# Placing of maxima pairs, a modulation product and the exponential table around the start of attention

**Profiler page.** The page is one execution under the profiler, slowest core; times in us unless marked ns, Lnnn a source line. Parts: engine busy times, 40 slices in busy tenths (PEclk is TensorE's granted clock), DMA queues, the critical chain, the costliest instruction groups (busy, mean ns, idle before and its releaser), DMA issues.

```text
span 1848.0 us, 35259 instructions
## 1 busy us (share of the span) xinstructions
PE 1809.8 (98%) x13132; PEld 818.5 (44%) x13133; DVE 1496.0 (81%) x2717; ACT 1484.2 (80%) x1940; POOL 352.1 (19%) x437
## 2 busy tenths in 40 slices
PE   9999999999999999999999999999998999999997
PEld 5533333333333333333333333333325566699996
DVE  6788999999999999999999999999934522254553
ACT  5549999999999999999999999999996511244442
POOL 5645111020000000000000100001000077223332
PEclk8999999999999999999999999999999999999998
DMA  6332122221111111111212111122114723322221
GB/s 222 132 104 78 52 84 68 81 87 46 48 59 41 41 44 44 54 49 47 89 40 87 56 51 48 41 69 73 34 53 151 313 96 120 117 71 74 71 71 48
DMA packets 81127, 145.81 MB, mean 79 GB/s; under 512 B 12546, under 2 KB 47362, under 8 KB 80980
## 3 DMA queue, kind: packets, MB, share of 16 engines
q1 hardware_dynamic: 72108, 118.40, 19.3%
q0 software_dynamic: 7936, 24.01, 3.8%
q10 hardware_dynamic: 936, 1.44, 0.3%
HBM read 92.94 MB, written 50.61 MB: 78 GB/s over the span
## 4 chain that ended last, share of the span: by engine, by line
PE 50%; DVE 40%; ACT 4%; DMA 3%; issue 1%; SPq 1%; POOL 1%; ACTq 0%; POOLq 0%; DVEq 0%
DVE mx L1169 29%; PE ps L1122 10%; DVE mx L1180 9%; PE ps L1860 8%; PE ps L1111 7%; PE ps L1064 6%; PE ps L1410 6%; PE ps L1883 4%; PE ps L1746 3%; ACT prob L1234 3%; PE ps L689 2%; DMA k_high<-qk_parts 2%; PE ps L706 1%; DMA n_rows<-n 1%; SPq L944 1%
## 5 line engine op out<-in xcount | busy, mean ns | idle before, releaser
L1169 DVE TENSOR_REDUCE mx<-ps 128x1 f32<-128x512 f32 x1558 | 986.7, 684 | 20.6 <-PE ps L1064 12.8
L1234 ACT ACTIVATE prob<-ps 128x1024 f32<-128x1024 f32 x1024 | 993.9, 1024 | 5.8 <-PE ps L1111 4.8
L1064 PE MATMUL ps<-k_high,q_high 64*128 64x512 bf16 x2048 | 577.7, 382 | 6.5 <-DVE mx L1169 3.7
L1122 PE MATMUL ps<-prob,vs 128*32 128x512 f32 x4096 | 546.4, 605 | 0.7 <-ACT prob L1234 0.7
L1111 PE MATMUL ps<-q_high,k_high 64*128 64x512 bf16 x2048 | 490.8, 376 | 3.6 <-ACT prob L1234 1.8
L1111 PE MATMUL ps<-q_low,k_low 34*128 34x512 bf16 x2048 | 491.0, 377 | 0.0
L1064 PEld LDWEIGHTS ps<-k_high,q_high 64*128 64x128 bf16 x2048 | 143.4, 93 | 561.0 <-DVE mx L1169 439.8
L1180 DVE TENSOR_REDUCE mx<-unit_sb 128x1 f32<-128x512 f32 x490 | 330.7, 675 | 0.0
L1215 ACT COPY unit_sb<-ps 128x512 f32<-128x512 f32 x490 | 288.1, 588 | 8.6 <-PE ps L1064 8.4
L1111 PEld LDWEIGHTS ps<-q_low,k_low 34*128 34x128 bf16 x2048 | 143.5, 94 | 117.1 <-issue 0.3
L1263 POOL CAST mb<-turned_sb 16x128 bf16<-16x128 f32 x32 | 9.0, 281 | 850.5 <-ACT turned_sb L1222 833.2
(11 more groups left out here) (164 smaller groups left out, 1464.6 us busy)
## 6 DMA issues: line engine op xcount, KB each, us to landing
k_high<-qk_parts SPq DMA_DIRECT2D x126, 128.0 KB
qk_parts<-parts SPq DMA_DIRECT2D x32, 384.0 KB, 3.3
k_low<-qk_parts SPq DMA_DIRECT2D x128, 64.0 KB
head_out<-head_out_sb SPq DMA_DIRECT2D x32, 256.0 KB, 10.8
q_high<-qk_parts SPq DMA_DIRECT2D x126, 64.0 KB
sorted_in<-zero_row POOLq DMA_DIRECT2D x13, 390.0 KB, 6.8
xs<-sorted_in SPq DMA_DIRECT2D x39, 130.0 KB
q_low<-qk_parts SPq DMA_DIRECT2D x64, 64.0 KB
```

The lines of the kernel that those rows point to most:

```text
L1064: pe.matmul(ps[:, ring.bank((n, m, u)), :], q_high[p][mine, t * P:(t + 1) * P], k_high[p][mine, c * CH:(c + 1) * CH], start=True, stop=Tru ...
L1122: mm = pe.matmul(ps[32 * j:32 * j + 32, 7, :], vs[buf(h)][:, kt, :], prob[:, kt % 2, j * CH:(j + 1) * CH], start=(kt == 0), stop=(kt == KT ...
L1169: dve.tensor_reduce(mx[n % 2][:, at, c:c + 1], ps[:, ring.bank(what), :], AX.X, ALU.max).then_inc(s_ring, 1)
L1234: act.activation(prob[:, kt % 2, :].rearrange("p (u c n) -> p u c n", u=2, c=2)[:, :, half, :], ps[:, 2 * half:2 * half + 2, :], ACT.Exp). ...
```

**Timings so far.**

| what | us |
|---|---|
| time, median of 3 (lowest, highest) | 1850.56 (1846.8, 1853.37) |
| the profiled execution's own time | 1850.2 |
| its span | 1848.0 |
| PE busy / DVE busy / ACT busy / POOL busy | 1809.8 / 1496.0 / 1484.2 / 352.1 |
| mean granted TensorE clock, share of full | 0.992 |

**Reference program.**

```python
mod = (silu(c) @ wmod).reshape(2, 6, 1, -1)            # modulation of both batches
sa, ca, ga, sb, cb, gb = (mod[:, i] for i in range(6)) # ga, gb: magnitude at least 0.25
h = layernorm(x) * (1 + ca) + sa
Q, K, V = (h @ W.T + b + 2 * (h @ A.T @ B.T) for q, k, v)   # 16 heads of 16
attn = softmax(Q @ K.T / 4)                            # 2 x 16 heads, 2048 x 2048 each
x = x + ga * lora_linear_o(attn @ V)
h = layernorm(x) * (1 + cb) + sb
logits = h @ gate_w.T                                  # 8 experts, the best one is taken
out = x + gb * (swiglu_shared(h) + swiglu_expert[argmax](h * sigmoid(max(logits))))
```

**Change tried.** In chunks 4 to 7 one pair of maxima goes between the two columns of V's product instead of behind it, and VectorE adds V's bias one pair later. In the last chunk the fourth modulation product goes ahead of V's second half, and two pairs of head 1 go behind the first scores of head 0. ScalarE's dummy exponential, which loads the table, stands behind the copy of the third modulation product. The wait for the last Q bank, the wait for the last V, and ScalarE's wait for the last remainder stand later, one by one where they are needed, and the two buffers of `prob` are exchanged. SyncE sends head 0's maxima rows before the stores of the last chunk.

```diff
@@ -669,8 +669,8 @@
             store(CPB + 2, 0, 1)
             stack_low(sp, (0, 1), 1)
             store(CPB + 2, 2, 3)
+            maxima(sp, (0, 0))
             store(NCH - 1, 0, 1)
-            maxima(sp, (0, 0))
             store(NCH - 1, 2, 3)
 
         def project_tensor(pe):
@@ -698,9 +698,11 @@
                                    wmod[:, k, (c % 2 + 1) * 512:(c % 2 + 2) * 512], start=(k == 0), stop=(k == 1))
                 mm.then_inc(s_mrow, 1)
 
-            def v(g, half):
+            def v(g, half, pair=None):
                 pe.wait_ge(s_vbank_free, 2 * g + half + 1)
                 for c in range(2):
+                    if c and pair is not None:
+                        pair_beside(pair)
                     t = 2 * half + c
                     for k in range(HALF):
                         mm = pe.matmul(ps[:, 7, c * D:(c + 1) * D], hT[g % CPB][:, k, t * P:(t + 1) * P],
@@ -730,8 +732,7 @@
                     pair_beside(m + 1)
                     qk(g, 2 * i + 1, m + 2)
                     pair_beside(m + 3)
-                    v(g, i)
-                    pair_beside(m + 4)
+                    v(g, i, m + 4)
                     if i == 0:
                         pair_beside(m + 5)
             g, m = NCH - 1, PER_CHUNK * (NCH - 1 - CPB)
@@ -744,18 +745,15 @@
             modulation(0)
             pair_beside(m + 2)
             qk(g, 1, m + 3)
-            v(g, 0)
-            pair_beside(m + 4)
+            v(g, 0, m + 4)
             modulation(1)
             pair_beside(m + 5)
             qk(g, 2, m + 6)
             modulation(2)
             pair_beside(m + 7)
             qk(g, 3, m + 8)
+            modulation(3)
             v(g, 1)
-            pair_beside(m + 9)
-            modulation(3)
-            pair_beside(m + 10)
 
         def project_scalar(act):
             act.sem_inc(s_qbank_free, AHEAD)
@@ -828,10 +826,12 @@
                 if o == 0:
                     take_turned(act, 0)
                 take_modulation(o)
+                if o == 2:
+                    act.activation(std[:, 0, 0:1], eps[:, 0:1], ACT.Exp)
             middle(UQ * NCH - 1)
 
-        V_AFTER = {PER_CHUNK * (g - CPB) + 6 * i + 3: (g, i) for g in range(CPB, NCH - 1) for i in range(2)}
-        V_AFTER[PER_CHUNK * (NCH - 1 - CPB) + 3] = (NCH - 1, 0)
+        V_AFTER = {PER_CHUNK * (g - CPB) + 6 * i + 4: (g, i) for g in range(CPB, NCH - 1) for i in range(2)}
+        V_AFTER[PER_CHUNK * (NCH - 1 - CPB) + 4] = (NCH - 1, 0)
         V_AFTER[PER_CHUNK * (NCH - 1 - CPB) + 8] = (NCH - 1, 1)
 
         def project_vector(dve, step):
@@ -1094,8 +1094,6 @@
 
         def attend_tensor(pe):
             pe.sem_inc(s_prob_free, AHEAD)
-            pe.wait_ge(s_qbank_free, AHEAD + UQ * NCH)
-            pe.wait_ge(s_vbank_free, 1 + 2 * NCH)
 
             def scores(h, kt, i):
 
@@ -1120,7 +1118,7 @@
                 pe.wait_ge(s_exp_free, AHEAD + 2 * KT * num(h) + 2 * kt + 2)
                 for j in range(CPB):
                     mm = pe.matmul(ps[32 * j:32 * j + 32, 7, :], vs[buf(h)][:, kt, :],
-                                   prob[:, kt % 2, j * CH:(j + 1) * CH], start=(kt == 0), stop=(kt == KT - 1))
+                                   prob[:, (kt + 1) % 2, j * CH:(j + 1) * CH], start=(kt == 0), stop=(kt == KT - 1))
                 mm.then_inc(s_prob_free, 1)
 
             def turn(h, after):
@@ -1152,8 +1150,12 @@
             pe.wait_ge(s_rows, 1)
             pe.wait_ge(s_mod, 4)
             scores((0, 0), 0, 0)
+            pe.wait_ge(s_qbank_free, AHEAD + UQ * NCH)
             scores((0, 0), 0, 1)
+            for m in range(BESIDE - 2, BESIDE):
+                max_pair(pe, (0, 1), m)
             scores((0, 0), 1, 0)
+            pe.wait_ge(s_vbank_free, 1 + 2 * NCH)
             for n in range(NH):
                 turn((0, n), min(NH - 1 - n, 2))
 
@@ -1224,14 +1226,14 @@
         def attend_scalar(act):
             act.sem_inc(s_exp_free, AHEAD)
             act.sem_inc(s_hstore, 16)
-            act.activation(std[:, 0, 0:1], eps[:, 0:1], ACT.Exp)
-            act.wait_ge(s_qf_free, UQ + UQ * NCH)
 
             def exps(n, kt):
                 act.wait_ge(s_prob_free, KT * n + kt + 1)
+                if n == 0 and kt == 1:
+                    act.wait_ge(s_qf_free, UQ + UQ * NCH)
                 for half in range(2):
                     act.wait_ge(s_score, 2 * KT * n + 2 * kt + half + 1)
-                    act.activation(prob[:, kt % 2, :].rearrange("p (u c n) -> p u c n", u=2, c=2)[:, :, half, :],
+                    act.activation(prob[:, (kt + 1) % 2, :].rearrange("p (u c n) -> p u c n", u=2, c=2)[:, :, half, :],
                                    ps[:, 2 * half:2 * half + 2, :], ACT.Exp).then_inc(s_exp_free, 1)
 
             def head_copy(n):
```

**Effect.** New time over old: 0.997, so close to no change.

| | before | after |
|---|---|---|
| time, median (lowest to highest), us | 1849.33 (1846.21 to 1853.59), 19 runs | 1844.62 (1841.22 to 1852.33), 19 runs |
| profiled execution's own time / span, us | 1850.2 / 1848.0 | 1844.65 / 1842.5 |
| busy PE / DVE / ACT / POOL, us | 1809.8 / 1496.0 / 1484.2 / 352.1 | 1811.3 / 1496.0 / 1484.2 / 349.2 |
| mean granted clock | 0.992 | 0.997 |

The account below looks back on a forecast made before the run. TensorE is nearly always busy until its closed loop with VectorE from 153 us, so only starting that loop earlier counts. Gains 1.6 + 2.4 + 0.8 + 0.4 = 5.2 us give 1845.4 us, between 1841.0 and 1849.5.

Parts of the forecast that it names:

- The pair in V: Chunks' V product: one pair inside V removes the first pair's 1.06 us wait; gain 3 x 0.55 = 1.6 us, at most 3.2.
- The handover without the clock: Projection to attention: scores start near 142.5 us, exponentials near 143.0, so attention's loop starts 2.4 us sooner.
- The clock: First weighing in attention: shorter waits may avoid the half clock; 1.6 us if wholly avoided, 0.8 us at even odds.
- Smaller waits: In the last chunk: 0.4 us gained from smaller waits.
- The way to slower: Start of attention: moved pairs hold scores behind V's last addition, half clock lasts some 6 us more; 1854 us, slower 0.05.

**Why the prediction was right in its sum, and which terms were off.**

The forecast was 1845.4 us, 5.2 us less than 1850.56. Measured were 1844.62 us against 1849.33, and by the ratio of 0.997 a gain of 5.5 us (4.1 to 7.0). That is on the border of 0.3% (5.55 us) at which the forecast had split its chances. In the traces the changed part of the program, from the turning of chunk 5's rows (the transposes ahead of its projection) to the third weighing of attention, became 6.49 us shorter, so the terms together were 1.3 us too small, and that their sum lies so near the timed gain is in part luck.

**The main cause:** TensorE waits less in two places, and its clock no longer falls to half in the second. The handover from projection to attention is 3.91 us shorter (from the transpose of head 0's maxima to the third weighing, 31.59 us before, 27.68 after); 1.59 of these are the clock. Another 2.58 us, of which some 0.28 lie ahead of the first moved pair, come from a pair of maxima products put inside V's first half in place of two pairs in a row behind it. The steady loop took the earlier start and moved on with it: in one trace each the rest of the program was 1693.49 us before and 1692.28 after.

**The pair in V: the mechanism right, the size too small.** The prediction took 0.55 us a chunk, 1.6 us in all, since it expected the pair behind V to wait about 0.5 us for VectorE, which has two maxima and V's addition to do. In the trace the pair directly behind V does not wait at all, and the one after it loses 0.20 us. Two steps of this term were mis-sized. The remaining wait is 0.20 us and not 0.5: the pairs around V are 1.38 us apart, as in the rest of the chunk, VectorE needs 1.28 us for a pair, and it meets the addition (0.68 us) with nothing overdue. The other step was put at nothing: V cut in two takes TensorE longer, 2.77 us for V's first half and two pairs, against 2.64 in one piece without the wait. So an undisturbed chunk gains 0.68 us (17.80 to 17.12) and not 0.86. The part that ends with the transpose of the maxima gains 1.00 us, 0.32 more, and the first one 0.90, of which some 0.28 are that wait ahead of the first moved pair. With this part alone the part up to the transpose was 2.50 us shorter and the kernel took 1847.13 us (ratio 0.9994, interval 0.9985 to 1.0003, so the timed runs alone do not show this gain); with only this part undone it was back at 56.79 us, against 56.97 before and 54.39 with the whole change.

**The handover without the clock: right.** The prediction had the first scores start 1.3 us sooner and the first exponential 2.4 us, and counted 2.4. Measured from the transpose, the scores start 1.57 us sooner (20.88 to 19.31), and the exponential 2.43 us (22.46 to 20.03). Of the 3.91 us, 2.32 are left without the clock. The first scores no longer wait for the copy of the last modulation product (0.66 us before), and two pairs are out of their way: with TensorE's old order put back the first scores came after 20.62 us again. The second moved pair waits for VectorE for 0.79 us and holds the scores behind it, as was said, by under 1 us.

**The clock: the mechanism right, the odds too even.** Before, TensorE waited 1.60 us for the first exponential, was then granted half the clock (0.50, the level of 1.2 GHz) from about 148 to 151 us, and the first weighing took 1.94 us. The prediction counted half of 1.6 us, 0.8. In the handover after, the half clock is gone: the granted share is 1.00 and the weighing takes 1.07 us. The same work of TensorE, from the first scores of the second key tile to the third weighing, took 8.07 us before and 6.48 in three kernels that kept the full clock. So the fall cost 1.59 us, the 1.6 of the prediction, and the term that was mis-sized is the half of it that the even odds took away. This was tested by itself: with the table load left behind the last copy, and only the two pairs moved into the wait (and the pair in V), the first exponential still came 1.59 us behind the first scores, but TensorE's clock stayed at 1.00 and the handover took 29.49 us instead of the 31.44 with the pair in V alone. The clock averaged over whole executions bears it out: in 60 runs of the two kernels whose trace has the fall its mean is 0.9932, in 67 runs of the six others 0.9940; 3.4 us at half would make 0.0009. (Single runs lie between 0.990 and 0.997, so only the means of many runs tell.) The Trainium skill, TensorE: Matmul & The Clock Gate, Part 1, has the clock at either half or full, by how busy the engine has been; the shares of 0.50 and 1.00 in these traces agree.

**What the parts of the handover are worth.** The prediction priced the early table load, TensorE's order and the moved pairs together, and the clock beside them, and left open which part brings how much. The runs show that the parts must not be added. All had the pair in V changed. With ScalarE's part put back the handover was 28.30 us, with TensorE's order put back 28.89 us, with both old 31.44 us, and with both new 27.68 us. So TensorE's order gives 3.14 us alone, ScalarE's part 2.55 us alone, and both 3.76 us, not 5.69. Of the 1.93 us between, 1.43 are the clock, which either part saves by itself: that is what the half clock cost with both old. Another 0.26 are the early DMA of the maxima rows, which is in each of the three new kernels but not in the 31.44 us, and only 0.24 are left, whose cause was not looked for. With TensorE's new order in place ScalarE's part, the load of 1.28 us and the wait for GpSimd's last remainder, is worth only 0.62 us. The Trainium skill, ScalarE: Activation LUTs, What ACT_TABLE_LOAD costs, gives about 1283 ns for the load; the 1.28 us here agree, but they are a price on ScalarE and not on the end of the kernel.

**Smaller waits.** The prediction added 0.4 us for them without naming one. The 0.32 us more in the last chunk, just ahead of the transpose of the maxima, came with the pair in V. Sending the maxima rows first is another: with it undone TensorE waits 0.18 us for that DMA, and the first scores come 0.26 us later. The way to slower (the moved pairs stretching the half clock by 6 us) did not come: with these pairs moved and only the pair in V beside them, the clock stayed at full.

**What stays open.** The traces give 6.49 us between their landmarks, the timed median 4.7, the ratio 5.5 with an interval that holds both. In the profiled execution of after the program's first part ran 2.20 us longer than in that of before, and its end 1.21 us shorter. Both differ between executions of any of these kernels (64.39 to 68.15 us for the first part), so no cause within the change was looked for. What of TensorE's idle time decides that the clock falls was not taken apart: seen at the handover were only a longest wait of 1.60 us with the fall, in two kernels, and of 0.74 to 0.98 us without it, in the six others. How long the wait is and how much TensorE idles in all were not varied apart.

**What to carry to other kernels.**

At a seam between two stages count what each engine waits for and put independent work of the next stage into that wait: the wait was 1.6 us, and the fall of the clock behind it cost as much again (1.59 us). When two parts of a change shorten the same wait, do not add them; undo one at a time. For a few microseconds in 1850, compare stretches between landmarks in the traces, since the spread of whole runs (11 us here) hides the parts.

**What the hardware showed.**

- The start of an execution differs by some microseconds with the same work. Eight adapter products (L555) that the change does not touch took 2.14 us at 6.1 us in the execution of before and 3.77 us in that of after. Of the eight traces only that of after has it so slow; the others have 1.99 to 2.32 us. It looks like the clock, though the profile of after prints a granted clock of 1.00 there: a group of eight transposes (L565) took 1.95 us at 13.23 and 1.91 at 22.39 in that same trace, and 1.04 from 27.79 on. In the trace of before the clock is 0.50 from about 8 to 21 us. So the mean granted clocks of the two traces, 0.992 and 0.997, cannot be compared:

```profile
6.08 2.14 PE L555 MATMUL ps<-loB,loA 8*128 8x256 f32 x8 [0.75 <-DMA loB<-in_loB]
```

```profile
6.09 3.77 PE L555 MATMUL ps<-loB,loA 8*128 8x256 f32 x8
```

- A single wait of 1.60 us at the seam was followed by 3.4 us at half clock, in a kernel whose TensorE is 98% busy, and these cost 1.59 us. With waits of 0.74 to 0.98 us at the same place the clock did not fall.
